# Graph attention and experts on one core: who makes the values in the set-up, and how tiles 0 and 1 alternate masks and chunks

**Profile.** How to read it: one execution, slowest core, us unless ns; L and a number is a source line. 1 busy time by engine, 2 the same in 40 slices (tenths; PEclk the granted TensorE clock), 3 DMA queues, 4 the chain that set the end, 5 groups by cost and what they waited for, 6 DMA issues and landing times.

```text
span 1207.5 us, 26029 instructions
## 1 busy us (share of the span) xinstructions
PE 1132.9 (94%) x7573; PEld 1038.4 (86%) x7574; DVE 1019.5 (84%) x2526; ACT 792.1 (66%) x1157; POOL 426.1 (35%) x417
## 2 busy tenths in 40 slices
PE   5969999999999999999999996199999999999996
PEld 4658999999999999999999995188888888888885
DVE  6966899999999999999999976478888888888884
ACT  2576777777777777777777751266666666666663
POOL 3520122222222221222222202346565555566553
PEclk9889999999999999999999999599999999999999
DMA  8242444343444444343535313133534454525430
GB/s 253 35 74 36 73 65 75 66 76 66 75 71 72 75 68 79 64 83 62 84 63 84 62 15 106 49 95 52 149 52 102 126 141 129 145 52 150 100 49 4
DMA packets 64004, 98.99 MB, mean 82 GB/s; under 512 B 11703, under 2 KB 38328, under 8 KB 63906
## 3 DMA queue, kind: packets, MB, share of 16 engines
q0 software_dynamic: 35824, 52.58, 27.3%
q1 hardware_dynamic: 28082, 45.19, 12.9%
HBM read 216.36 MB, written 19.10 MB: 195 GB/s over the span
## 4 chain that ended last, share of the span: by engine, by line
PE 90%; DVE 5%; DMA 3%; issue 1%; ACT 1%; POOL 1%; POOLq 0%; DVEq 0%
PE bank L1394 18%; PE bank L1139 16%; PE bank L1408 11%; PE bank L1240 10%; PE bank L1239 10%; PE bank L1241 10%; PE bank L1265 8%; PE bank L1270 4%; PE bank L1291 1%; PE bank L1160 1%; PE bank L1169 1%; DVE xnv L780 1%; DMA out<-ysc,cidx 1%; DVE E L809 1%; DMA lists<-expert_lists,list_row 0%
## 5 line engine op out<-in xcount | busy, mean ns | idle before, releaser
L1239 PE MATMUL bank<-V,pc 128*128 128x258 f32 x1024 | 310.6, 303 | 4.8 <-DVE pc L825 4.8
L1240 PE MATMUL bank<-V,pc 128*128 128x258 f32 x1024 | 291.3, 284 | 0.0
L1241 PE MATMUL bank<-V,pc 128*128 128x258 f32 x1024 | 288.9, 282 | 0.0
L1394 PE MATMUL bank<-wup,xT 128*128 128x512 f32 x948 | 241.4, 403 | 0.9 <-DVE xT L1047 0.9
L530 ACT ACTIVATE pc<-bank 128x512 fp32r<-128x512 f32 x256 | 152.3, 595 | 120.4 <-PE bank L1139 115.4
L1394 PEld LDWEIGHTS bank<-wup,xT 128*128 128x128 f32 x948 | 174.8, 191 | 36.4 <-DVE xT L1047 1.3
L825 DVE TENSOR_TENSOR pc<-bank,pc 128x512 fp32r<-128x512 f32 x256 | 175.6, 686 | 30.2 <-ACT pc L530 27.9
L1239 PEld LDWEIGHTS bank<-V,pc 128*128 128x128 f32 x1024 | 193.5, 189 | 5.9 <-DVE pc L825 5.9
L1241 PEld LDWEIGHTS bank<-V,pc 128*128 128x128 f32 x1024 | 195.6, 191 | 0.0
L504 POOL DMA_INDIRECT out<-ysc,cidx x79 | 137.9, 1746 | 163.3 <-DMA out<-ysc,cidx 75.6
L1240 PEld LDWEIGHTS bank<-V,pc 128*128 128x128 f32 x1024 | 195.4, 191 | 0.0
(11 more groups left out here) (162 smaller groups left out, 1649.6 us busy)
## 6 DMA issues: line engine op xcount, KB each, us to landing
wexp<-in_L_ffn_w SPq DMA_DIRECT2D x243, 512.0 KB, 8.0
adjb<-in_adj POOLq DMA_DIRECT2D x128, 256.0 KB, 4.8
token_rows<-xrow SPq DMA_DIRECT2D x32, 130.0 KB, 5.3
E<-in_x SPq DMA_DIRECT2D x8, 512.0 KB, 9.1
xin<-in_x SPq DMA_DIRECT2D x32, 128.0 KB, 5.2
out<-xin SPq DMA_DIRECT2D x32, 128.0 KB, 4.3
xg<-token_rows,gidx POOLq DMA_INDIRECT x79, 3.6
out<-ysc,cidx POOLq DMA_INDIRECT x79, 3.8
```

Source lines behind the costliest of these rows:

```text
L1239: mm(acc[:, 0:VW], hi, V[:, j, 0, :], start=j == 0, stop=False)
L1240: mm(acc[:, 0:VW], hi, V[:, j, 1, :], start=False, stop=False)
L1241: ins = mm(acc[:, 0:VW], lo, V[:, j, 0, :], start=False, stop=j == T - 1)
L1394: ins = mm(acc[:, 0:HID], xT[:, r % WR, a, k * P:(k + 1) * P], wup[:, r % 2, n, b, k * HID:(k + 1) * HID], start=(k, a, b) == terms[0], st ...
```

**Timings so far.**

| what | before |
|---|---|
| median of 3 runs (lowest to highest) | 1215.92 us (1211.2 to 1216.15) |
| span of the profiled execution | 1207.5 us |
| busy PE, DVE, ACT, POOL | 94%, 84%, 66%, 35% |
| PE busy in 15 to 65 us, by 5 us | 4.07, 5.00, 5.00, 5.00, 3.99, 4.41, 3.60, 5.00, 5.00, 3.87 us |
| granted PE clock in the same stretches | 1.00 six times, 0.66, 0.50, 0.82, 1.00 |
| ACT copy in the set-up, 128x1024 and 128x512 | 1.06 us, 0.59 us |
| DVE subtraction from PSUM, 128x512 (line 825) | 0.69 us |

**Task.**

```python
def _L0_gnn_ref(h, adj, W, a, w_ih, w_hh, b_ih, b_hh):   # h = layernorm(x), 4096 x 256; adj 4096 x 4096
    Wh = h @ W
    e = leaky_relu(Wh @ a[:F] + (Wh @ a[F:]).T, 0.2)
    att = softmax(where(adj > 0, e, -9e15), axis=1)
    h_prime = att @ Wh
    gi, gh = h_prime @ w_ih.T + b_ih, h @ w_hh.T + b_hh
    ...                                                 # gates r, z, n
    return (1.0 - z) * n + z * h

x = x + _L0_gnn_ref(layernorm(x), adj, W, a, w_ih, w_hh, b_ih, b_hh)
x = x + _L0_ffn_ref(layernorm(x)[None], gate_w, gate_b, w1, w2, w3)[0]   # 16 experts, two for each token
```

**Patch.** ScalarE normalises tiles 2 and 3 of each group, and VectorE tiles 0 and 1. `xn0` is no longer scaled in place: ScalarE makes `hi` with the scale in its copy, one instruction a tile, and VectorE makes `lo` as product minus `hi`; GpSimd makes no rests. The mean terms `nmr` are made for each group. Target terms come ahead of source terms on TensorE. For tiles 0 and 1, `first_body` puts the logits, masks and exponentials of the next tile between the chunks.

```diff
@@ gpsimd
-            def value_lo(g):
-                pool.wait_ge(s_hi, g + 1)
-                nc.gpsimd.tensor_tensor(V[:, g * 4:g * 4 + 4, 1, 0:F], xn0[:, g * 4:g * 4 + 4, :],
-                                        V[:, g * 4:g * 4 + 4, 0, 0:F].bitcast(F32), ALU.subtract).then_inc(s_lo, 1)
...
@@ scalar
+            def normalise(g):
+                act.wait_ge(s_nmr, g + 1)
+                for t in range(g * 4 + 2, g * 4 + 4):
+                    nc.scalar.activation(xn0[:, t, :], xs[:, t, :], ACT.Identity, scale=rstd[:, t:t + 1],
+                                         bias=nmr[:, t:t + 1]).then_inc(s_xna, 1)
+
             def value_hi(g):
-                act.wait_ge(s_xb1, g + 1)
-                act_copy(V[:, g * 4:g * 4 + 4, 0, 0:F], xn0[:, g * 4:g * 4 + 4, :]).then_inc(s_hi, 1)
+                act.wait_ge(s_b, g + 1)
+                act.wait_ge(s_xn, g * 2 + 2)
+                act.wait_ge(s_xna, g * 2 + 2)
+                for t in range(g * 4, g * 4 + 4):
+                    ins = nc.scalar.activation(V[:, t, 0, 0:F], xn0[:, t, :], ACT.Copy, scale=bD[:, t:t + 1])
+                ins.then_inc(s_hi, 1)
...
+            normalise(0)
             copy_xnT(0, 0)
             copy_xnT(0, 1)
             for g in range(NG):
                 if g + 1 < NG:
+                    normalise(g + 1)
+                if g >= 1:
+                    value_hi(g - 1)
+                if g + 1 < NG:
                     copy_xnT(g + 1, 0)
                     copy_xnT(g + 1, 1)
-                if g >= 1:
-                    value_hi(g - 1)
-                value_scale(g)
                 target_terms(g)
                 if g % 2 == 1:
                     logits(0, g // 2)
+                value_scale(g)
+            act.wait_ge(s_b, NG)
             act_copy(V[:, :, 0, F], bD[:, :]).then_inc(s_vh, 1)
-            for q in range(Q):
-                weights(0, q)
+            value_hi(NG - 1)
+            weights(0, 0)
+            weights(0, 1)
             chunk_hi(0)
-            value_hi(NG - 1)
             chunk_hi(1)
+            weights(0, 2)
+            weights(0, 3)
...
+            def first_body(i):
+                if i == 1:
+                    remake_xn(0)
+                for c in range(CPT):
+                    chunk_hi(i * CPT + c + 2)
+                    if c < Q:
+                        logits(i + 1, c)
+                    else:
+                        weights(i + 1, c - Q)
+                    if i == 0:
+                        for n in range(2 * c, min(2 * c + 2, 13)):
+                            weights_step(n)
+                    if i == 1 and c == 5:
+                        copy_hT(i)
...
@@ vector
             def normalise(g):
                 dve.wait_ge(s_rs1, g + 1)
-                for r in range(4):
-                    t = g * 4 + r
+                four = slice(g * 4, g * 4 + 4)
+                V_.scalar_tensor_tensor(out=nmr[:, four], in0=xmv[:, four, 0], scalar=-1.0, in1=rstd[:, four],
+                                        op0=ALU.mult, op1=ALU.mult).then_inc(s_nmr, 1)
+                for t in range(g * 4, g * 4 + 2):
                     V_.tensor_scalar(xn0[:, t, :], xs[:, t, :], xmv[:, t, 0:1], rstd[:, t:t + 1], ALU.subtract,
                                      ALU.mult).then_inc(s_xn, 1)
-            def scale_values(g):
+            def source_scale(g):
                 dve.wait_ge(s_b, g + 1)
-                dve.wait_ge(s_xn, g * 4 + 4)
                 V_.tensor_scalar(sS[:, g * 4:g * 4 + 4], accs[g % 2][:, 0:8:2], REST * LSC, None, ALU.mult).then_inc(s_sc1, 1)
-                for r in range(4):
-                    t = g * 4 + r
-                    ins = V_.tensor_scalar(xn0[:, t, :], xn0[:, t, :], bD[:, t:t + 1], None, ALU.mult)
-                ins.then_inc(s_xb1, 1)
+
+            def value_lo(g):
+                dve.wait_ge(s_hi, g + 1)
...
+                for t in range(g * 4, g * 4 + 4):
+                    ins = V_.scalar_tensor_tensor(out=V[:, t, 1, 0:F], in0=xn0[:, t, :], scalar=bD[:, t:t + 1],
+                                                  in1=V[:, t, 0, 0:F].bitcast(F32), op0=ALU.mult, op1=ALU.subtract)
+                ins.then_inc(s_lo, 1)
...
                     statistics(g + 2)
+                source_scale(g - 1)
+                if g >= 2:
+                    value_lo(g - 2)
                 if g >= 5:
                     less_one(0, g - 5)
-                scale_values(g - 1)
-                if g >= 6:
-                    mask_logits(0, g - 6)
+                    mask_logits(0, g - 5)
...
+            def first_body(i):
+                if i == 1:
+                    combine(0)
+                for c in range(CPT):
+                    chunk_lo(i * CPT + c + 2)
+                    if c < Q:
+                        less_one(i + 1, c)
+                        mask_logits(i + 1, c)
+                    if c == Q - 1:
+                        row_max(i + 1)
+                    if c == 6 and i == 1:
+                        hT_lo(i)
+                    if i == 0:
+                        for n in range(max(2 * c, 5), min(2 * c + 2, 13)):
+                            weights_lo(n)
...
-            for i in range(T - 1):
+            first_body(0)
+            first_body(1)
+            for i in range(2, T - 1):
                 body(i)
...
@@ tensor
-                pe.wait_ge(s_xn, g * 4 + 2 * h + 2)
+                pe.wait_ge((s_xn, s_xna)[h], g * 2 + 2)
...
+                target_terms(g)
                 for r in range(4):
                     source_term(g * 4 + r)
-                target_terms(g)
```

More of the change, by code:

```diff
@@ L202, in gnn_moe @@
         s_rs2 = sem("deviation_of_x1_done")
-        s_xn = sem("xn_made")
+        s_xn = sem("xn_made_by_vector")
+        s_xna = sem("xn_made_by_scalar")
         s_xt = sem("xn_transposed")
@@ L206, in gnn_moe @@
         s_b = sem("value_scales_done")
-        s_xb1 = sem("values_scaled")
         s_hi = sem("value_hi_done")
@@ L227, in gnn_moe @@
         s_nmr = sem("mean_terms_done")
+        s_bs = sem("biases_added")
         s_hp = sem("h_prime_done")
@@ L361, in body @@
                     if i == 2:
-                        sp.wait_ge(s_nmr, 1)
+                        sp.wait_ge(s_bs, 1)
                     if i >= 3:
@@ L445, in _ @@
                                     pattern=[[1, P]], channel_multiplier=-1).then_inc(s_const, 1)
-            deviation(1)
-            for g in range(2, NG):
+            for g in range(1, NG):
                 deviation(g)
[L449 to L460, removed]
+                if g == 4:
+                    load_adj(0, 0)
+                    load_adj(0, 1)
+                if g == 5:
+                    load_adj(0, 2)
+                    load_adj(0, 3)
+            for q in range(Q):
+                pool.wait_ge(s_ms, q + 1)
+                load_adj(1, q)
             def deviation2(i):
@@ L535, in copy_xnT @@
                 if g >= 3 and h == 0:
-                    act.wait_ge(s_db, g - 2)
+                    act.wait_ge(s_sd, g - 2)
                 act_copy(xnT[:, g % 3, :, 2 * h * P:(2 * h + 2) * P].rearrange("p k (r m) -> p r k m", r=2),
@@ L573, in logits @@
                     act.wait_ge(s_dpe, 2 * q + 2)
-                    act.wait_ge(s_xn, (q + 1) * 4)
+                    act.wait_ge(s_xn, (q + 1) * 2)
+                    act.wait_ge(s_xna, (q + 1) * 2)
                 if n == 1 and q == 0:
-                    act.wait_ge(s_xn, T)
+                    act.wait_ge(s_xn, 2 * NG)
+                    act.wait_ge(s_xna, 2 * NG)
                 if n >= 2 and q == 0:
@@ L625, in remake_xn @@
                 if n == 0:
-                    act.wait_ge(s_nmr, 1)
+                    act.wait_ge(s_nmr, NG)
                 if n >= 2:
@@ L662, in body @@
                         weights(i + 1, c - 1)
-                    if i == 0:
-                        for n in range(2 * c, min(2 * c + 2, 13)):
-                            weights_step(n)
                     if c == 2 and live(i, 2):
@@ L777, in normalise @@
                 dve.wait_ge(s_rs1, g + 1)
-                for r in range(4):
-                    t = g * 4 + r
+                four = slice(g * 4, g * 4 + 4)
+                V_.scalar_tensor_tensor(out=nmr[:, four], in0=xmv[:, four, 0], scalar=-1.0, in1=rstd[:, four],
+                                        op0=ALU.mult, op1=ALU.mult).then_inc(s_nmr, 1)
+                for t in range(g * 4, g * 4 + 2):
                     V_.tensor_scalar(xn0[:, t, :], xs[:, t, :], xmv[:, t, 0:1], rstd[:, t:t + 1], ALU.subtract,
                                      ALU.mult).then_inc(s_xn, 1)
-            def scale_values(g):
+            def source_scale(g):
                 dve.wait_ge(s_b, g + 1)
-                dve.wait_ge(s_xn, g * 4 + 4)
                 V_.tensor_scalar(sS[:, g * 4:g * 4 + 4], accs[g % 2][:, 0:8:2], REST * LSC, None, ALU.mult).then_inc(s_sc1, 1)
-                for r in range(4):
```

(33 more changed lines are left out.)

**Effect.** Change in run time: -0.64%.

| | before | after |
|---|---|---|
| median of 10 runs (lowest to highest) | 1213.97 us (1207.7 to 1217.82) | 1206.38 us (1198.19 to 1217.64) |
| span of the profiled execution | 1207.5 us | 1210.4 us |
| first value matmul of tile 0 starts | 74.35 us | 73.87 us |
| first value matmul of tile 1 starts | 103.20 us | 98.84 us |
| first GRU matmul (tile 2) starts | 120.54 us | 114.32 us |

The time ratio is 0.9936, with a 95% interval of 0.991 to 0.9962: about 7.8 us faster. One launch of the change, at 1217.64 us, counts as slow, and the ratio is of the others. The profiled execution of the change is one of its slower launches and longer than that of before, so whole spans say nothing here. Marks inside the traces do: the first GRU matmul, behind which nothing is changed, comes 6.22 us earlier.

What follows compares the result with a forecast made beforehand. The prediction took TensorE as nearly the set-up's bound, with VectorE deciding whether it stays busy. Terms of 5 + 2 + 5 us, with about 1 us in tile 0, made 13 us: 1203 us, range 1194 to 1211 us.

Steps and rivals of the forecast that it cites:

- a faster set-up: Set-up: with scalings and half the normalisings off VectorE, the half-clock stretch of about 8 us shrinks or vanishes; 5 us.
- GpSimd's last rest: Start of tile 0's first chunk: GpSimd's last rest no longer lies there; 1 to 2 us, summed as 2.
- a gap of TensorE at tile 1: Tile 2's masks, made in tile 1: the chain's 7 us away from TensorE should mostly close; 5 us.
- 1 us from tile 0: Tile 0, with tile 1's masks now between its chunks: gains little, about 1 us.
- the first two terms: Set-up and start of the first chunk: 5 us from faster groups plus 2 us from GpSimd's last rest.
- The other two: Tiles 0 and 1: 5 us from the gap at tile 1 plus about 1 us in tile 0.
- all three engines then pace near 5 us a group: Set-up, each group of four tiles: TensorE about 4.5 us, VectorE about 4.6 us, ScalarE about 4.8 us.
- the last target copy: End of the set-up: this copy, at 63.9 us before, was to come 4 to 6 us earlier.
- taking its waits in order: Slower case: ScalarE bounds the set-up at 6 us or more a group, clock halved, 1224 us; chance of slower 0.05.
- 25 us of TensorE work in 27 us: Tile 0: TensorE was held to be nearly full already, so the new order would gain little there.

**Why the time came out as predicted and the way there did not.**

The forecast was 1203 us, 13 us less: 5 us from a faster set-up, 2 us from GpSimd's last rest, 5 us from a gap of TensorE at tile 1, 1 us from tile 0. The measured median is 1206.38 us against 1213.97 us, and the ratio of 0.9936 means 7.8 us. The direction and the range held. The main cause is the new order of tiles 0 and 1: with it alone, on the old set-up, the kernel took 1206.08 us against 1213.43 us (ratio 0.9956), and with the whole change but the old order it took 1213.07 us (ratio 1.0011). So the new set-up gave nothing that can be told from noise under either order. Of the 13 us, the first two terms (7 us) brought 0.48 us up to the first value matmul. The other two (6 us) brought 5.7 us, but mostly at another place than forecast; that their sum came out is luck.

**The set-up (5 us forecast): missed.** The step that failed is "all three engines then pace near 5 us a group", and with it the last target copy, which was to come 4 to 6 us earlier and came at 64.81 us instead of 63.90 us. The work of ScalarE and VectorE was forecast rightly: 4.8 and 4.6 us a group, and they are busy 10.9 and 10.0 us in 15 us, or 5.0 and 4.6 us in a group of 6.83 us (its 0.35 us for a rest and 0.37 us for a scaled copy were low, as both took 0.42 us). What was left out is the order in which ScalarE meets its waits. It normalises two tiles of a group only after the value scale of two groups before, which needs TensorE's source terms; TensorE needs the normalised tiles for its next transposes. The chain of waits of the changed kernel shows the ring (start us, us, what):

```profile
43.70 1.12 PE bank L1185 x4
44.81 2.80 PE bank L1218 x4
47.61 1.69 PE bank L1206 x16
...
49.33 0.05 ACT bD L534
...
49.89 0.60 ACT xnv L539
...
50.53 1.11 PE bank L1185 x4
51.65 2.81 PE bank L1218 x4
...
54.48 0.61 ACT Dp L552
...
55.11 1.10 ACT E L583
```

One turn is 50.53 - 43.70 = 6.83 us. In every second turn, as from 50.53 us, the chain goes through ScalarE's target copy and logits in place of the source terms, which end within 0.2 us of them. The waiting cost twice: TensorE stood idle for 0.74 us, and its granted clock averaged 0.73, so that the target product took 3.01 us in place of 1.96 us. The clock is the larger part. With the same set-up but the old order of tiles 0 and 1, the trace holds one turn in which the clock was still full behind the gap (TensorE's timeline):

```profile
22.27 0.66 PE L1156 MATMUL bank<-ident,xnv 128*128 128x128 f32 x4 [0.75 <-ACT xnv L539]
22.77 1.88 PE L1189 MATMUL bank<-xnT,wrep 128*128 128x512 f32 x4
...
27.61 0.66 PE L1156 MATMUL bank<-ident,xnv 128*128 128x128 f32 x4 [0.78 <-ACT xnv L539]
28.10 3.37 PE L1189 MATMUL bank<-xnT,wrep 128*128 128x512 f32 x4
```

It took 27.61 - 22.27 = 5.34 us, near the forecast's 5; the next, with the target product at 3.37 us, took 6.98 us. Moving ScalarE's normalising ahead of that value scale, with every instruction kept, ended the set-up's products at 57.86 us instead of 66.45 us, and the kernel took 1195.69 us (ratio 0.9866 to the kernel before). So the gain that was forecast for the set-up was there to be had, and this ring, with the clock that fell behind its gaps, held it back.

That ScalarE "taking its waits in order" could keep TensorE's gaps and half clock was the forecast's own way to a slower kernel. It happened in the set-up, though it did not cost what was feared. In the two profiled executions the set-up's products ended 2.6 us later than before (66.45 against 63.86 us), but in the kernels with only one half of the change they ended at 64.81 us with the new set-up and at 66.45 us with the old one. So the set-up neither gained nor lost more than launches differ.

In 30 to 60 us TensorE was busy 13.51 us of each 15 us, with 0.74 us idle a group, and was granted 0.73. That is a mean between its two levels of 1.2 and 2.4 GHz: in each group the target product took 3.01 us, and the source terms behind it 1.84 us, as at the full clock. The Trainium skill, page "TensorE: Matmul & The Clock Gate", section "A second HAM failure mode: psum-queue depth-cycling", tells of a kernel in which short idles between groups of matmuls are frequent enough that the clock goes back and forth between its two levels. The trace agrees, with 0.73 where the gaps were and, in the kernel with the normalising moved ahead, 0.96 in 30 to 45 us where most were gone.

**GpSimd's last rest (2 us forecast): wrong reason.** The first value matmul never waited for it; before, it waited 1.48 us for VectorE's `lo` copy of the first chunk, and the last rest, which started only at 74.60 us, is needed only by the last chunk of a tile. The way from the set-up's last product to the first value matmul did shrink, from 74.35 - 63.86 = 10.5 us to 73.87 - 66.45 = 7.4 us. One visible part is that ScalarE makes two exponentials ahead of the first copy instead of four (2.19 us against 4.27 us). In these two traces the later end of the set-up took 2.6 us of it back, and the first value matmul came 0.48 us earlier.

**Tile 1's gap and tile 0 (5 and 1 us forecast): the sum right, the places not.** From the first value matmul to the first GRU matmul the kernel needs 40.45 us instead of 46.19 us, 5.7 us against the 6 us forecast. But the gap of 7 us at tile 1 was a misreading: that the chain leaves TensorE at 101.59 us and returns at 108.94 us says who ended last, not that TensorE stood still. It was fully busy in 100 to 105 us and 3.25 us in 105 to 110 us, so 1.75 us idle in all. Most of the saving is in tile 0, where "little" was forecast: from its first value matmul to tile 1's it takes 24.97 us instead of 28.85 us, 3.9 us less. From there to the first GRU matmul another 1.9 us was saved. TensorE's busy time in these stretches (stretch; length; PE busy us; granted clock; DMA share; GB/s) is, for tiles 0 and 1 before, for tile 0 after, and for tile 0 with the new order alone:

```profile
74.35:103.20 28.85, 25.50 (x172) 0.95 0.31 46
103.20:120.54 17.34, 15.59 (x131) 1.00 0.39 61
73.87:98.84 24.97, 24.02 (x175) 0.99 0.32 46
75.58:100.76 25.18, 25.04 (x172) 0.94 0.38 53
```

So TensorE had stood idle for 3.35 us in tile 0, which the forecast's "25 us of TensorE work in 27 us" made too small (it was 23.6 us of 27). In the change 0.95 us of idle time is left, and part of the 3.9 us is a higher clock at the first chunk. But with the new order alone, at a clock no higher than before, the idle time fell to 0.14 us and 3.7 us were saved: the order does it, not the clock. ScalarE's timeline before shows where the idle time came from:

```profile
74.91 4.26 ACT L579 ACTIVATE E<-Dp,sS 128x1024 f32<-128x1024 f32 x4
79.07 0.58 ACT L530 ACTIVATE pc<-bank 128x512 fp32r<-128x512 f32 x1
...
84.51 1.15 ACT L584 ACTIVATE E<-E,nmu 128x1024 f32<-128x1024 f32 x1 [3.62 <-DVE nmu L819]
...
86.30 0.60 ACT L530 ACTIVATE pc<-bank 128x512 fp32r<-128x512 f32 x1
```

ScalarE made four logits in one block (4.26 us) and then waited 3.62 us at an exponential for the row's maximum, with the copies that TensorE needed (`pc`) queued behind both.

The late transfer of the last adjacency quarter behind GpSimd's rest, which the chain before names, is not the cause: with the changed set-up and the old order it was issued at 68.36 us instead of 76.55 us, and the kernel was no faster.

Open: the mark at the first GRU matmul accounts for 6.2 us of the 7.6 us between the medians. The rest was not traced to a place; single launches of one kernel differ by 10 us and more. The first value matmul also moves by 1.2 to 1.6 us between traces with the same set-up (74.35 and 75.58 us for the old one, 73.87 and 72.23 us for the new one).

**What to carry to other kernels.**

Busy time a group is a lower bound on the pace, and the order in which engines meet their waits can keep all of them above it: follow one item around all engines, and place work that needs only early inputs (here the normalising) ahead of the wait for a late one. Where one engine serves a stream of short jobs that TensorE needs and a block for the next tile, cut the block into pieces between the jobs. And a stretch of the chain that runs through other engines is not idle time of TensorE; read that from its busy time in the stretch.

**What the runs showed of the hardware.**

TensorE's granted clock fell where only short gaps were seen: its mean was 0.73 in a stretch in which TensorE was busy 13.51 us of 15 us, and idle 0.74 us in each group of 6.83 us. The length of a gap alone does not tell what follows. In the kernel with the normalising moved ahead, the target product took 2.95 us behind a gap of 0.84 us, and 1.88 us, as at the full clock, behind one of 0.79 us. In the kernel before it took 1.96 us behind a gap of 1.01 us, and 3.76 us behind one of 1.99 us.

Four scaled ScalarE copies of 128x256 take 1.69 us in a row, where one plain 128x1024 copy took 1.06 us. How much of this is the cut and how much the scale was not told apart.

VectorE's scalings of the kernel before were not all slowed alike: one of four was held up. Around 50 us four took 3.35 us, and one alone 2.56 us of them, beside GpSimd's transfer issue and rest; four others took 1.13 us, though GpSimd's 128x4 deviation (35.37 to 36.40 us) ran beside them:

```profile
35.48 1.13 DVE L789 TENSOR_SCALAR xnv<-xnv,bD 128x256 f32<-128x256 f32 x4
...
49.47 3.35 DVE L789 TENSOR_SCALAR xnv<-xnv,bD 128x256 f32<-128x256 f32 x4
...
50.25 2.56 DVE L789 TENSOR_SCALAR xnv<-xnv,bD 128x256 f32<-128x256 f32 x1
50.64 2.01 POOL L430 TENSOR_TENSOR V<-xnv,V 128x1024 fp32r<-128x1024 f32 x1
```

The Trainium skill, page "SBUF — State Buffer", section "Who interferes with whom", says that a VectorE instruction in a two-port mode and a GpSimd instruction exclude each other for a whole instruction. The trace agrees: the scaling that started at 50.25 us ended at 52.81 us, 0.16 us behind the rest's end at 52.65 us. That the scalings run in such a mode no run here shows by itself. Yet freeing VectorE from the rests was worth little here: in the changed set-up it waited 17.8 us for ScalarE.
